# Two-layer graph network with experts: three rotating weight areas, one ring for raw weights, and 64-column gate and value products for slots of at most 64 tokens

### What does this kernel compute?

```python
def _moe_forward(x, router_w, router_b, w1, b1, wg, bg, wv, bv, w2, b2):
    scores = xf @ router_w + router_b            # xf: 1024 x 512, 8 experts
    probs = softmax(scores)
    topk_p, topk_i = top_k(probs, 2)
    gates = zeros.at[arange(T)[:, None], topk_i].set(topk_p)
    h = einsum('td,edh->teh', xf, w1) + b1[None]                    # w1: 8 x 512 x 1024
    gated = silu(einsum('teh,ehf->tef', h, wg) + bg[None]) * (einsum('teh,ehf->tef', h, wv) + bv[None])
    y = einsum('tef,efd->ted', gated, w2) + b2[None]                # wg, wv: 8 x 1024 x 1024; w2: 8 x 1024 x 512
    out = einsum('ted,te->td', y, gates)
    return out
```

### What does the change do?

The three areas of split weights rotate: an expert's up and down pieces and the next expert's up pieces stand in three areas, and the next down pieces go to the area that this expert's up pieces leave. All raw pieces, up and down alike, pass one ring of eight buffers in one order, each loaded when the buffer's last piece has been split. Up to eight of the next expert's down pieces are split in the last slot of an expert of several slots; an expert of one slot doesn't do that, and the expert behind it splits these pieces at its own start. VectorE computes these times, and the number of slots of over 64 tokens, into a second table of words. In a slot with 64 tokens or fewer, gate and value products have 64 columns in place of 128; the hidden and output products stay. The loops are written out as three experts twice and two more, with two versions of the gate and value products in each, chosen by a branch. The load of the edge counts, which the second graph layer needs, no longer waits for the last slot's value product, since its place in memory is another area. Of the diff the new lines are shown, and of the loops over experts those of VectorE and TensorE; ScalarE splits at the same times.

```diff
+    HALF_SLOT = 64
+    EARLY = ((0, 4), (4, 6), (6, 8))
...
+    RING = 8
...
+        ring = ([X_flat[:, r * PIECE:(r + 1) * PIECE] for r in range(4)] + [region(at, PIECE) for at in (4096, 5120, 6144)]
+                + [U[:, UPP * PIECE:(UPP + 1) * PIECE]])
+        AREAS = (UP0, DOWN, UP1)
+        def up_area(phase):
+            return AREAS[2 * phase % 3]
+        def down_area(phase):
+            return AREAS[(2 * phase + 1) % 3]
...
+            own(nc.vector.scalar_tensor_tensor(cmp8[0:1], spread(PS[0:1, 1, 0:E], 1, E, 8), float(HALF_SLOT), k128[0:1],
+                                               ALU.add, ALU.is_gt))
+            own(nc.vector.tensor_reduce(sm[0:1, 7, 0:E], cmp8[0:1], AX, ALU.add))
...
+            own(nc.vector.tensor_scalar(alone, slots, 0.0, 15.0, ALU.is_equal, ALU.mult))
+            def with_field(words, last_is=True):
+                if last_is:
+                    own(nc.vector.tensor_scalar(field[:, E - 1:E], field[:, E - 1:E], 0.0, 15.0, ALU.mult, ALU.add))
                 own(nc.vector.scalar_tensor_tensor(words, words, 16.0, field, ALU.mult, ALU.add))
+            own(nc.vector.tensor_scalar(field, slots, 1.0, None, ALU.min))
+            with_field(words)
+            own(nc.vector.scalar_tensor_tensor(field, slots, 2.0, alone, ALU.min, ALU.add))
+            with_field(words)
+            own(nc.vector.tensor_copy(field, slots))
+            with_field(words)
+            own(nc.vector.tensor_tensor(slots, slots, alone, ALU.add))
+            own(nc.vector.tensor_scalar(slots[:, E - 1:E], slots[:, E - 1:E], 0.0, 15.0, ALU.mult, ALU.add))
+            own(nc.vector.scalar_tensor_tensor(slots, fulls, 16.0, slots, ALU.mult, ALU.add))
+            own(nc.vector.tensor_scalar(field[:, 1:E], alone[:, 0:E - 1], -1.0, 15.0, ALU.mult, ALU.add))
+            own(nc.vector.tensor_scalar(field[:, 0:1], field[:, 0:1], 0.0, None, ALU.mult))
+            with_field(slots, False)
+            own(nc.vector.tensor_scalar(field, alone, -1.0, 15.0, ALU.mult, ALU.add))
+            with_field(slots)
+            nc.vector.tensor_copy(plan[0:1, E + 1:2 * E + 1], slots)
...
@@ -446,9 +471,10 @@
         xT = region(3584, 2, DK, P, dt=f16)
         y_slot = region(8704, D)
...
+        def load_piece(eng, e, i):
+            w, rows, first = ((wv, P, i) if i < WVP else (w2, 2 * P, i - WVP) if i < DOWNP else
+                              (w1, P, i - DOWNP) if i < DOWNP + W1P else (wg, P, i - DOWNP - W1P))
             part = w[ds(e, 1), first * rows:(first + 1) * rows, :].rearrange("a (k p) c -> p (a k) c", p=P)
             to = ring[i % RING].rearrange("p (k c) -> p k c", k=rows // P)
             eng.dma_start(to, part).then_inc(ring_in[i % RING], 16)
...
+        def block_of(phase, i):
+            return down_area(phase) + i if i < DOWNP else up_area(phase + 1) + i - DOWNP
...
+        def low_of_pieces(dve, e, phase, pieces):
             for i in pieces:
...
+                split_low(ring[i % RING], block_of(phase, i))
+        UP_GROUPS = [range(DOWNP + g * (UPP // 3), DOWNP + (g + 1) * (UPP // 3)) for g in range(3)]
...
+                def load_pieces(place, e, following, pieces):
                     for i in pieces:
...
+                        sp.wait_ge(lo_done, place * EP + (UPP + i - RING + 1))
                         sp.sem_inc(all_stored, 1)
...
+                        load_piece(sp, e if i < DOWNP else following, i)
                 sp.wait_ge(first_ready, 1)
                 sp.dma_start(b2_bc, row_bc(b2[0], D)).then_inc(b2_in, 16)
...
+                def next_bias(place, word):
+                    done = nc.s_assert_within(field_of(sp, word, 16, 31, 0, SLOTS0 - 3), 1, SLOTS0 - 3,
+                                              skip_runtime_bounds_check_because="every expert has a slot")
+                    sp.wait_ge(y_sb, done + 1)
+                    sp.sem_inc(all_stored, 1)
+                    sp.dma_start(b2_bc, b2[ds(expert_at(sp, word), 1), :].broadcast_to([P, D])).then_inc(b2_in, 16)
+                with sp.Fori(1, E - 1) as place:
+                    word = word_of(sp, place)
+                    e, following = expert_at(sp, word), expert_at(sp, word_of(sp, place + 1))
+                    load_pieces(place, e, following, range(DOWNP + W1P))
+                    next_bias(place, word)
+                    load_pieces(place, e, following, range(DOWNP + W1P, EP))
+                word = word_of(sp, E - 1)
+                load_pieces(E - 1, expert_at(sp, word), None, range(DOWNP))
+                next_bias(E - 1, word)
...
+                def expert(e, phase):
+                    n, base, times = plan_of(dve, e)
+                    early, late, third = early_of(dve, e)
+                    biases_of((phase + 1) % 3, expert_at(dve, word_of(dve, e + 1)))
+                    with dve.Fori(0, n) as j:
+                        s = base + j
+                        def split(when, place, phase, pieces):
+                            with dve.If(j == when):
+                                low_of_pieces(dve, place, phase, pieces)
+                        split(late, e, phase, range(EARLY[2][1]))
+                        with dve.If(j < 1):
+                            low_of_pieces(dve, e, phase, range(EARLY[2][1], DOWNP))
+                        for g in range(3):
+                            split(times[g], e, phase, UP_GROUPS[g])
+                        split(early, e + 1, phase + 1, range(*EARLY[0]))
+                        gated_half(phase, s, 0)
+                        low_of_x(s + 1)
+                        low_of_gated(s, 0)
+                        split(third, e, phase, UP_GROUPS[2])
+                        split(early, e + 1, phase + 1, range(*EARLY[1]))
+                        gated_half(phase, s, 1)
+                        low_of_gated(s, 1)
+                        with dve.If(j == times[3]):
+                            dve.wait_ge(bias_here, e + 2)
+                            hidden_whole((phase + 1) % 3, s + 1)
+                        with dve.If(j < times[3]):
+                            hidden_whole(phase, s + 1)
+                        low_of_hidden(s + 1)
+                        split(early, e + 1, phase + 1, range(*EARLY[2]))
+                        dve.wait_ge(y_ps, s + 1)
+                        dve.wait_ge(y_stored, s * 16 + 16)
+                        dve.wait_ge(b2_in, e * 16 + 16)
+                        nc.vector.scalar_tensor_tensor(y_slot, PS[:, 6, :], 1.0 / (W_UP * G_UP), b2_bc, ALU.mult,
+                                                       ALU.add).then_inc(y_sb, 1)
+                with dve.Fori(0, 2) as three:
+                    for phase in range(3):
+                        expert(three * 3 + phase, phase)
+                for e in (6, 7):
+                    expert(e, e % 3)
             @block.tensor
...
+                def expert(e, phase):
+                    up, down = up_area(phase), down_area(phase)
+                    n, base, (_, _, _, last_slot) = plan_of(pe, e)
+                    full = full_of(pe, e)
+                    with pe.Fori(0, n) as j:
+                        s = base + j
+                        def next_tokens():
+                            pe.wait_ge(xg_in, s * 16 + 32)
+                            x_transposes()
+                        def gates_and_values(cols):
                             pe.wait_ge(hT_ready, s * 2 + 2)
                             pe.wait_ge(lo_done, e * EP + UPP)
...
+                            gate_or_value(up + W1P, 2, g_ps, cols)
+                            pe.wait_ge(lo_done, e * EP + (UPP + WVP))
+                            gate_or_value(down, 4, v_ps, cols, next_tokens)
+                        with pe.If(j < full):
+                            gates_and_values(P)
+                        with pe.If(j == full):
+                            gates_and_values(HALF_SLOT)
+                        with pe.If(j < last_slot):
+                            hidden(up, s + 1)
+                        with pe.If(j == last_slot):
+                            pe.wait_ge(lo_done, e * EP + (EP + W1P))
+                            hidden(up_area(phase + 1), s + 1)
+                        pe.wait_ge(lo_done, e * EP + EP)
+                        pe.wait_ge(y_sb, s + 1)
+                        for h in range(2):
+                            pe.wait_ge(gT_ready, s * 2 + 1 + h)
+                            last = product(PS[:, 6, :], [
+                                (lambda a, k=k: gT[:, a, k, :],
+                                 lambda b, k=k: half(down + WVP + k // 2, b, range(k % 2 * D, (k % 2 + 1) * D)))
+                                for k in range(4 * h, 4 * h + 4)], h == 0, h == 1)
+                        last.then_inc(y_ps, 1)
+                with pe.Fori(0, 2) as three:
+                    for phase in range(3):
+                        expert(three * 3 + phase, phase)
+                for e in (6, 7):
+                    expert(e, e % 3)
...
```

(166 more changed lines are left out.)

76 lines of the change are left out of this document (16 added, 60 removed).

### Where does the old version spend its time?

The page is one execution under the profiler, slowest core; times in us unless marked ns, Lnnn a source line. Parts: engine busy times, 40 slices in busy tenths (PEclk is TensorE's granted clock), DMA queues, the critical chain, the costliest instruction groups (busy, mean ns, idle before and its releaser), DMA issues. The chain is left out here.

```text
span 1225.9 us, 31064 instructions
## 1 busy us (share of the span) xinstructions
PE 1029.2 (84%) x11972; PEld 800.2 (65%) x11973; DVE 656.8 (54%) x1281; ACT 401.5 (33%) x622; POOL 89.3 (7%) x131
## 2 busy tenths in 40 slices
PE   4799893877999999998999799998994499828991
PEld 2244363866999999987899788988893234623440
DVE  6998677766432222268734874458724914432334
ACT  1143343635331111156533653346513410101110
POOL 2000013300000000000000000000004100021002
PEclk9799896898999999998999999999997599758996
DMA  9920154985000000288505972075733300581225
GB/s 308 338 105 35 71 185 159 379 332 221 17 17 17 17 17 17 104 293 317 187 11 222 336 252 94 17 274 174 232 113 97 126 1 1 178 302 60 90 98 171
DMA packets 78053, 183.49 MB, mean 150 GB/s; under 512 B 6624, under 2 KB 25760, under 8 KB 77856
## 3 DMA queue, kind: packets, MB, share of 16 engines
q1 hardware_dynamic: 67664, 152.85, 34.9%
q0 software_dynamic: 7440, 24.39, 6.1%
q10 hardware_dynamic: 2880, 5.24, 1.1%
HBM read 145.76 MB, written 38.80 MB: 151 GB/s over the span
## 5 line engine op out<-in xcount | busy, mean ns | idle before, releaser
L1104 PE MATMUL PS<-R,U 128*128 128x128 f16 x9696 | 568.6, 223 | 49.7 <-DVE R L809 19.8
L1104 PEld LDWEIGHTS PS<-R,U 128*128 128x128 f16 x9696 | 563.3, 100 | 57.5 <-DVE R L809 19.2
L462 DVE SCALAR_TENSOR_TENSOR U<-U 128x1024 f16<-128x1024 f32 x96 | 117.5, 1224 | 54.8 <-ACT U L458 47.0
L838 DVE SCALAR_TENSOR_TENSOR R<-PS,R 128x128 f32<-128x128 f32 x160 | 45.0, 344 | 163.9 <-PE PS L1104 163.9
L1104 PE MATMUL PS<-U,R 128*128 128x512 f16 x480 | 106.9, 379 | 0.0
L458 ACT ACTIVATE U<-U 128x1024 f16<-128x1024 f32 x96 | 99.1, 1056 | 20.8 <-DVE U L462 20.4
L1281 ACT ACTIVATE R<-PS,R 128x128 f32<-128x128 f32 x160 | 45.2, 366 | 161.2 <-PE PS L1104 161.2
L1012 PE MATMUL PS<-U,R 128*128 x312 | 75.9, 403 | 15.0 <-DVE U L769 13.5
L462 DVE SCALAR_TENSOR_TENSOR U<-X,U 128x1024 f16<-128x1024 f32 x64 | 75.4, 1220 | 18.6 <-ACT U L458 18.3
L458 ACT ACTIVATE U<-X 128x1024 f16<-128x1024 f32 x64 | 64.3, 1049 | 50.4 <-issue 30.4
L1104 PEld LDWEIGHTS PS<-U,R 128*128 128x128 f16 x480 | 46.1, 98 | 51.9
(11 more groups left out here) (300 smaller groups left out, 873.9 us busy)
## 6 DMA issues: line engine op xcount, KB each, us to landing
U<-in_L_ffn_wg_dram SPq DMA_DIRECT2D x16, 2048.0 KB, 12.8
X<-in_L_ffn_wv_dram SPq DMA_DIRECT2D x48, 512.0 KB, 5.9
U<-in_L_ffn_w_dram SPq DMA_DIRECT2D x8, 2048.0 KB, 9.6
U<-in_L_ffn_W_dram SPq DMA_DIRECT2D x24, 512.0 KB, 9.4
R<-slots_x POOLq DMA_DIRECT2D x36, 256.0 KB, 3.0
R<-in_L_ffn_wv_dram SPq DMA_DIRECT2D x16, 512.0 KB, 7.4
X<-in_L_ffn_w_dram SPq DMA_DIRECT2D x16, 512.0 KB, 5.9
R<-in_L_ffn_w_dram SPq DMA_DIRECT2D x16, 512.0 KB, 5.3
```

The source lines that it names most:

```text
L462: nc.vector.scalar_tensor_tensor(half(block, 1, range(PIECE)), piece, W_UP, half(block, 0, range(PIECE)), ALU.mult, ALU.subtract).then_inc ...
L838: last = nc.vector.scalar_tensor_tensor(gated[:, f, :], PS[:, 4 + h, f % 4 * P:(f % 4 + 1) * P], bias_now[:, q, 2, f:f + 1], gated[:, f, : ...
L1104: last = nc.tensor.matmul(out, left(a), right(b), start=(start and n == 0 and a + b == 0), stop=(stop and n == len(pairs) - 1 and a == 1))
```

### How long did it take before?

| | |
|---|---|
| time, median of 3 runs | 1231.05 us (1227.62 to 1232.08) |
| the profiled execution, its own time | 1227.54 us |
| span of the profiled execution | 1225.9 us |
| granted TensorE clock, mean of the span | 0.91 |
| TensorE matmuls (PE) | 1029.2 us busy, 84% |
| TensorE weight loads (PEld, beside the matmuls) | 800.2 us, 65% |
| VectorE (DVE) | 656.8 us, 54% |
| ScalarE (ACT) | 401.5 us, 33% |
| matmuls of 128 columns at line 1104 (all products of the first mixture but the output product) | 9,696, 568.6 us busy, 49.7 us of idle time before them |
| splits of weight pieces (VectorE, line 462; ScalarE, line 458) | 1.22 us and 1.05 us each |

### What happened to the run time?

Run time went up by 1.0%.

The changed kernel takes 1243.52 us (median of 5 runs: four of 1236.14 to 1244.78 us and one of 2597 us, which is left out of the ratio and which no trace explains) against 1228.44 us for the kernel before (5 runs): a ratio of 1.0105, with a 95% interval of 1.0066 to 1.0143. It is slower by 1%. The profiled execution took 1236.14 us, with a span of 1234.5 us and a granted clock of 0.895.

What follows compares the result with a forecast made beforehand. TensorE was taken as the bound in the first mixture except at handovers between experts, where VectorE splits weight pieces. Sum: 1231 - 38 - 28 + 5 = 1170 us, range 1145 to 1200 us.

Steps and rivals of the forecast that it cites:

- handovers between experts: First mixture, where TensorE waits while VectorE splits weight pieces: spreading the splitting was to give about 38 us back.
- narrow slots: Gate and value products in slots of 64 tokens or fewer: four such slots, two of each kind, saving 28 us.
- more tables, words and branches: More table work, branches and a second word per expert: a cost of perhaps 5 us.
- the strongest way to a slower kernel: Branches around two long product versions stall TensorE's instruction stream: 112 us lost, about 1277 us; slower was given 0.06.
- Narrow matmuls: Gate and value products: 64 columns with new weights should cost 28 to 30 ns a matmul instead of 56.
- the prediction's own prices: Saving per narrow slot: about 10 us where TensorE is the bound, about 4 us in an expert of one slot.
- the earlier load of the edge counts: Load for the second graph layer: claimed to give nothing, since the gather behind the mixture ends later anyway.

### Why was the prediction wrong?

The prediction expected 1170 us, as the sum of 38 us back at the handovers between experts, 28 us from narrow slots, and 5 us for more tables, words and branches. Measured step by step, from 1229.0 us before: with the rotation, the ring of eight and the new splitting times, but 128 columns everywhere and no second version of the gate and value products, the kernel took 1214.5 us (14.5 us less); with the second version's code added and still 128 columns in both it took 1279.6 us (65.1 us more); with 64 columns in the second version, which is the change, it takes 1243.5 us (36.1 us less). The first step has an interval of its own (ratio 0.9843 to 0.9903); the kernel with both versions wide was run once, so the two steps on either side of it are uncertain by some us. Between the traces, of one execution each, they are 60.1 and 43.5 us.

**The main cause is the second version of the gate and value products as code.** It alone costs 65.1 us, more than the rotation and the narrow columns save together (50.6 us). TensorE's idle time named "issue" before the products rises from 7.4 us to 70.4 us in the changed kernel; with one version left in, and all else as changed, it is 15.4 us, and the first instruction queue fetches 51 packets of 16 KB instead of 82. Two such packets start inside each of the five longest gaps. The gaps stand where TensorE jumps over a version for the first time in an expert (5.4 to 6.4 us in the first slots of experts of several slots, 10.5 us in the first expert; 34.2 us in all), at the start of four experts and of the narrow version in the eighth expert (2.3 to 3.6 us; 13.9 us), ahead of or inside the hidden products of a last slot (3.4 to 4.5 us; 11.7 us), and inside the narrow products of single-slot experts (10.7 us). They don't stand in the slots between: in the expert of eight slots TensorE is busy for all of 180 us, from the second slot into the seventh, with the branches in each slot and not one instruction packet in the trace. So the cost goes with the packets, that is with fetching code, and not with the branch.

**The step that failed** is the price of the branches, a part of the 5 us for "more table work, branches and a second word": the second version cost 65.1 us. The right rows were at hand: a gap of 2.81 us named "issue" at the jump back of the loop over experts. The prediction named this mechanism as the strongest way to a slower kernel, but gave it a chance of 0.06 without a reason, left it out of the sum, and priced it at two gaps of 2.81 us in each of 20 slots (112 us). The price is not per slot: between the first and the last slot of the loop of eight the jumps cost nothing (180 us busy of 180), and no packet comes there. It is per expert, and an expert's loop of one to three slots has little to spread it over. In the changed kernel's trace it is 22 gaps of 3.2 us on average (70.4 us).

**Narrow matmuls** were sized rightly by the piece: 28 to 30 ns expected, 29 ns measured where code is there (288 in 8.40 us). Six slots are narrow, three of each kind, and not four; at the prediction's own prices (10 us in an expert of several slots, 4 us in one of a single slot) that is 42 us. So 28 us came near the measured 36.1 us in part by luck. Of 2,304 x (56 - 29) ns = 62 us that this could save, the trace shows 59.7 us less busy time than with both versions wide, and 16.2 us more idle time: 11.7 us of waits for VectorE, as the prediction had it for single-slot experts, and 4.5 us of issue. The issue time holds a new kind of gap: inside single-slot experts a narrow product uses up its code faster than it comes. There it ran in pieces of up to 127 or 128 matmuls with gaps of 0.3 to 2.0 us between them. At 29 ns 128 matmuls last 3.7 us, while q8 packets started 5.0 and 5.9 us apart (540 to 560 us). At 56 ns 128 matmuls last 7.1 us, and in the kernel with both versions wide those gaps are gone: three times 288, in 16.25 to 17.87 us, without one.

**Handovers** gave 14.5 us, not 38, with one version of the products. The waits ahead of the hidden products went, from 19.8 to 1.5 us. The waits for split pieces stayed, 13.9 us of 17.2, and issue rose by 8.0 us. The expert behind a single-slot expert still splits its down pieces at its own start, and its value product still waits for the eighth of them, 2.8 to 4.5 us each in four experts. VectorE begins them late: in one such expert (the eighth, in the changed kernel) 2.0 us of issue and 1.2 us for ScalarE's first half pass before the first piece, and eight pieces of 1.2 us then end 2.8 us behind the gate product. The matmuls behind such a gap stay slow, 7.1 to 7.2 us for 96 instead of 5.5 in four experts (granted clock 0.76 in the first of them, 1.00 in the group behind it); the busy time of all 128-column matmuls fell by only 2 us (566.4 against 568.6).

**Contention.** Instruction packets and weight loads stand on the page as shares of the same 16 DMA engines (0.4% for q8, 34.8% for q1 in the changed kernel). With loads cut to 64 columns a piece, three gaps of 5.4 to 6.2 us, beside 248 to 388 GB/s, fell to 2.8 to 3.6 us beside 0 to 3 GB/s. A fourth, of 6.4 us, grew to 10.2 us with 6 MB of other loads beside it; but 4 of those 6.4 us passed with nearly quiet DMA engines (31 GB/s), so loads don't explain every long gap. Fetching and loads fall together in time: in a single-slot expert of the changed kernel the DMA engines are busy for 75% of the stretch from 540 to 575 us, in which six q8 packets start.

**What the prediction had right:** the earlier load of the edge counts gave nothing; the second graph layer's first wait is 10.7 us before and after. It is for ScalarE's pass of 7.0 us over the counts, which starts only behind the last slot in both kernels.

### What carries over to other kernels?

A second unrolled version of a hot block was not free where it wasn't run: here it cost 65.1 us, with a gap of 5.4 to 10.5 us at the first jump over it in five experts and none at the repeats. So look at the code's first crossings apart from the repeats that follow, and don't go by the number of branches. In the profile this was idle time named "issue" (70.4 us, and 15.4 us with one version), together with the packets of the instruction queue (82 and 51). The loop of eight slots had a gap of 5.61 us in its first slot and none in the 180 us of later ones, so the later turns say nothing about the first. Look also at long straight runs of short matmuls: at 29 ns each they ran in pieces of up to 128 with gaps between them in single-slot experts, where those of 56 ns had none inside 288. The full DMA engines (275 GB/s) were not the whole of it: with cut loads, at 66 GB/s from 526 to 536 us, one gap of 1.03 us was left.

### What did the runs show of the hardware?

In the expert of eight slots the loop of TensorE jumps over 768 instructions in each turn (384 matmuls and as many weight loads), with no instruction packet in 185 us and TensorE busy for all of 180 us. In the single-slot expert at 540 us, 64-column matmuls at 29 ns outran their code while the DMA engines moved 275 GB/s: pieces of up to 127, with gaps of 0.28 to 1.68 us between them.

The first jump over the narrow version in an expert cost 3.31, 2.83 and 3.59 us at three places where cut weight loads left the DMA engines quiet (0 to 3 GB/s), and 5.61, 5.44 and 6.20 us at the same places beside whole loads (323, 388 and 248 GB/s). Two gaps stand apart: 6.44 us in the eighth expert, with 31 GB/s for 4 us of it, and 10.47 us in the first, where the DMA engines moved 388 GB/s; why they are longer is open. In all of them TensorE went on 1.9 to 2.1 us after the second packet had landed.

Matmuls of 64 columns with new weights each took 29 ns (288 in 8.40 us, changed kernel at 510 us), about half the 56 ns of 128 columns (288 in 16.24 us at 315 us).
